# Cosines through DRAM in two bands, and every sampling step summed on TensorE

**Trace summary.** One profiled execution on the slowest core, in us unless ns is written; L12 is line 12 of the kernel. 1 busy time (PEld: TensorE's weight loads), 2 busy tenths in 40 slices (PEclk: granted clock), 3 DMA queues, 4 the chain that ended last, 5 costly groups with the idle time before them and its releaser, 6 DMA issues. The chain is left out here.

```text
span 7908.3 us, 85346 instructions
## 1 busy us (share of the span) xinstructions
PE 5044.3 (64%) x27042; PEld 3292.7 (42%) x27042; DVE 5211.7 (66%) x5473; ACT 2715.3 (34%) x5192; POOL 5220.5 (66%) x5204
## 2 busy tenths in 40 slices
PE   5676877778867667688867767688777832222222
PEld 4343335545544336555545345455544411111111
DVE  6689567679964577689954676699854664444444
ACT  2488322256622412266612412366513300000000
POOL 0000047777777777777777777777777777777776
PEclk9888988888888889888888889888888965555555
DMA  3000143343343643343343643433334533333333
GB/s 86 24 0 0 67 142 114 111 126 99 99 133 111 188 154 109 109 126 101 101 136 112 200 140 111 132 100 100 122 116 148 167 120 113 112 113 112 113 113 104
DMA packets 444579, 887.74 MB, mean 112 GB/s; under 512 B 119136, under 2 KB 269976, under 8 KB 441294
## 3 DMA queue, kind: packets, MB, share of 16 engines
q0 software_dynamic: 248832, 679.81, 29.0%
q1 hardware_dynamic: 192078, 129.65, 5.7%
q10 hardware_dynamic: 3456, 75.50, 2.4%
HBM read 761.93 MB, written 121.53 MB: 112 GB/s over the span
## 5 line engine op out<-in xcount | busy, mean ns | idle before, releaser
L716 POOL DMA_INDIRECT gathered_corners<-gather_table,metas x5184 | 5213.6, 1006 | 2669.7 <-issue 1563.7
L1507 PE MATMUL ps<-ident,weighted_corners 128*128 128x128 f32 (+1 forms) x7680 | 1181.8, 323 | 894.3 <-DVE weighted_corners L810 865.6
L1507 PEld LDWEIGHTS ps<-ident,weighted_corners 128*128 128x128 f32 (+1 forms) x7680 | 1065.4, 162 | 1067.3 <-issue 522.9
L810 DVE TENSOR_TENSOR weighted_corners<-gathered_corners,ps 128x2304 f32<-128x2304 f32 x384 | 980.8, 2554 | 594.4 <-DMA gathered_corners<-gather_table,metas 468.1
L1251 ACT COPY sampled_by_channel<-ps 128x512 f32<-128x512 f32 x576 | 335.5, 583 | 3016.4 <-PE ps L1510 1561.1
L1587 PE MATMUL ps<-region,woff 128*128 (+2 forms) x3456 | 1191.0, 503 | 66.1 <-ACT ps L1370 42.8
L1510 PE MATMUL ps<-ident,weighted_corners 128*128 128x128 f32 (+1 forms) x960 | 229.8, 397 | 1311.7 <-DVE weighted_corners L829 1169.4
L1587 PEld LDWEIGHTS ps<-region,woff 128*128 128x128 f32 x3456 | 677.0, 199 | 545.5 <-issue 93.1
L1510 PEld LDWEIGHTS ps<-ident,weighted_corners 128*128 128x128 f32 (+1 forms) x960 | 152.7, 192 | 1382.5 <-issue 1253.5
L1494 PE MATMUL ps<-sampled_by_channel,w 128*64 128x256 f32 x2880 | 624.1, 426 | 11.3 <-ACT sampled_by_channel L1252 11.3
L823 DVE TENSOR_TENSOR ps<-gathered_corners,ps 128x1152 f32<-128x1152 f32 x136 | 185.3, 1362 | 595.5 <-DMA gathered_corners<-gather_table,metas 594.1
(11 more groups left out here) (232 smaller groups left out, 7424.8 us busy)
## 6 DMA issues: line engine op xcount, KB each, us to landing
gathered_corners<-gather_table,metas POOLq DMA_INDIRECT x5184
x_after_layer<-region ACTq DMA_DIRECT2D x8, 4608.0 KB, 15.6
gather_table<-work SPq DMA_DIRECT2D x192, 192.0 KB
region<-in_x_dram ACTq DMA_DIRECT2D x12, 1536.0 KB, 8.2
region<-x_after_layer ACTq DMA_DIRECT2D x4, 4608.0 KB, 15.4
res<-x_after_layer SPq DMA_DIRECT2D x144, 128.0 KB
out_dram<-ob SPq DMA_DIRECT2D x144, 128.0 KB
metas<-indices_and_weights SPq DMA_DIRECT2D x132, 90.0 KB
```

The source lines that it names most:

```text
L716: pool.indirect_dma_start(out=G[:, s % NG, k, :], out_offset=None, in_=table, in_offset=bass.IndirectOffsetOnAxis(ap=idx[:, s * KK + k:s * ...
L810: ins = ch.after().tensor_tensor(W[:].rearrange("p q (k c) -> p q k c", c=C), Gq, w4, ALU.mult)
L1507: mm = pe.matmul(out_m, W[:, q, 128 * m:min(128 * m + 128, KK * C)], ident[:, :], start=q == 0, stop=q == 3, is_transpose=True)
```

**Old kernel.**

| what | value |
|---|---|
| measured time, median of 3 runs | 7904.91 us (7898.88 to 7907.65) |
| profiled execution | 7910.05 us, span 7908.3 us |
| busy: TensorE, VectorE, ScalarE, GpSimd | 64%, 66%, 34%, 66% of the span |
| gathers (L716) | 5184, 5213.6 us busy |
| steps weighted by L810 (phases ahead of the offsets) | 384 |
| steps weighted by L812, L814, L817 (offsets phases) | 56 |
| steps weighted by L823 to L829 (the last stage) | 136 |
| stretch 6400 to 7900 us (the last stage) | 1194 gathers, GpSimd busy 1128.54 us, granted clock 0.57 |
| stretch 4780 to 4880 us (a stage that prepares and samples) | 79 gathers, GpSimd busy 76.01 us, granted clock 0.90 |

**Computes.**

```python
def _similarity(x):
    p = _unfold3x3(x)
    c = p[:, :, KK // 2:KK // 2 + 1]
    dot = jnp.sum(c * p, axis=1)
    nc = jnp.sqrt(jnp.sum(c * c, axis=1))
    nk = jnp.sqrt(jnp.sum(p * p, axis=1))
    cos = dot / (jnp.maximum(nc, EPS) * jnp.maximum(nk, EPS))
    return jnp.concatenate([cos[:, :KK // 2], cos[:, KK // 2 + 1:]], axis=1)
...
sim = _similarity(x)
om = _conv3x3(jnp.concatenate([x, sim], axis=1), cm_weight, cm_bias)
o1, o2, m = jnp.split(om, 3, axis=1)
mask = jax.nn.sigmoid(m)
return _deform_conv(x, jnp.concatenate([o1, o2], axis=1), mask, weight, bias)
# _deform_conv: for each pixel and each of 9 taps, four corners are gathered at
# (y + dy, x + dx), weighted bilinearly and by the mask, summed, and multiplied by weight
```

**Patch.** The cosines are made in two bands of the flat layout, partitions 0 to 63 and 64 to 124. The dot products of the first band are loaded while the cosines phase is at tile 15, floored on VectorE after tile 17, made into cosines after tile 19 and stored at tile 21. The offsets phase starts once the first band is stored, and waits for the second ahead of its seventh pair of tiles. Every sampling step takes the form that only some took before: one product of all corners on VectorE into W, and the sum of the four corners by accumulating transposes on TensorE. The loop over cosine tiles on VectorE is written out.

```diff
+BAND_PIECES = ((0, 64), (64, PIECES))
+BAND_TILE, BAND_FLOOR, BAND_COSINES, BAND_STORED, BAND_PAIRS = 12, 17, 19, 21, 6
...
                 for t in range(RT):
+                    if t == BAND_TILE + 3:
+                        for e in range(2):
+                            sp.wait_ge(cos_put[e], 48 * ((BAND_TILE + 2 - e) // 2) + 48)
+                        load_dots(0)
+                    if t == BAND_STORED:
+                        store_cosines(0)
...
                 for e in range(2):
                     sp.wait_ge(cos_put[e], 24 * RT + 48)
-                piece = lambda planes: planes.rearrange("k (p f) -> p k f", f=CUT)
...
+                load_dots(1)
...
-                sp.wait_ge(cos_made, 1)
-                sp.dma_start(piece(cos_dram), dots.rearrange("p (k f) -> p k f", f=CUT)).then_inc(cos_stored, 16)
+                def between():
...
+                    store_cosines(1)
+
                 sp.wait_ge(cos_stored, 16)
                 sp.wait_ge(cst_zeroed, 1)
...
                 for q in range(PAIRS):
+                    if q == BAND_PAIRS:
+                        sp.wait_ge(cos_stored, 32)
                     load_cosines(q, q % 2)
+                    if q == 1:
+                        between()
...
-                    if sum_on_pe:
-                        v.wait_ge(transposed, g * STEPS + (s + 2))
-                        w4 = w.rearrange("p (k q) -> p q k", q=4).unsqueeze(3).to_broadcast([128, 4, KK, C])
-                        ins = ch.after().tensor_tensor(W[:].rearrange("p q (k c) -> p q k c", c=C), Gq, w4, ALU.mult)
-                    elif prepare:
-                        ch.own(ch.after().tensor_tensor(Gs, Gs, w.unsqueeze(2).to_broadcast([128, 4 * KK, C]), ALU.mult))
-                        G2 = G[:, b]
-                        ch.own(ch.after().tensor_tensor(G2[:, :, 0:2 * C], G2[:, :, 0:2 * C], G2[:, :, 2 * C:4 * C], ALU.add))
...
-                        ins = ch.after().tensor_tensor(V[:, s % 2].rearrange("p (k c) -> p k c", c=C), G2[:, :, 0:C], G2[:, :, C:2 * C], ALU.add)
-                    else:
...
+                    v.wait_ge(transposed, g * STEPS + (s + 2))
+                    w4 = w.rearrange("p (k q) -> p q k", q=4).unsqueeze(3).to_broadcast([128, 4, KK, C])
+                    ins = ch.after().tensor_tensor(W[:].rearrange("p q (k c) -> p q k c", c=C), Gq, w4, ALU.mult)
...
+                def make_cosines(band):
+                    a, b = BAND_PIECES[band]
+                    v.wait_ge(norm_root, band + 1)
+                    ch.own(ch.after().reciprocal(norm2[a:b], norm2[a:b]))
+                    d3 = dots[a:b].rearrange("p (i k f) -> p i k f", i=2, f=CUT)
+                    for i in range(2):
+                        ch.own(ch.after().tensor_tensor(d3[:, i], d3[:, i], norm2[a:b, i * CUT:(i + 1) * CUT].unsqueeze(1).to_broadcast([b - a, 4, CUT]),
+                                                        ALU.mult))
+                    ch.named(ch.after().tensor_tensor(dots[a:b], dots[a:b], norm2[a:b, 2 * CUT:], ALU.mult), cos_made, band + 1)
...
                     for m in range(5):
                         out_m = ps[:, 5, 128 * m:128 * m + 128] if m < 4 else ps[0:64, 6, 0:128]
-                        if sum_on_pe:
-                            for q in range(4):
-                                mm = pe.matmul(out_m, W[:, q, 128 * m:min(128 * m + 128, KK * C)], ident[:, :],
-                                               start=q == 0, stop=q == 3, is_transpose=True)
-                        else:
-                            mm = pe.transpose(out_m, V[:, s % 2, 128 * m:min(128 * m + 128, KK * C)], ident[:, :])
+                        for q in range(4):
+                            mm = pe.matmul(out_m, W[:, q, 128 * m:min(128 * m + 128, KK * C)], ident[:, :],
+                                           start=q == 0, stop=q == 3, is_transpose=True)
```

More of the change, by code:

```diff
@@ L78 @@
                        (3, 1): ((3, 0),), (3, 2): ((3, 1),), (3, 3): ((4, 0), (4, 1))}}
+BAND_PIECES = ((0, 64), (64, PIECES))
+BAND_TILE, BAND_FLOOR, BAND_COSINES, BAND_STORED, BAND_PAIRS = 12, 17, 19, 21, 6
+assert BAND_PIECES[0][1] * CUT + PAD2 + 1 <= (BAND_TILE * ROWS + ROWS + 2) * PAD2
+assert ((BAND_PAIRS - 1) * 2 * ROWS + 2 * ROWS + 3) * PAD2 + 3 <= BAND_PIECES[0][1] * CUT
 TAKEN_AT = {True: (5, 9), False: (3, 3)}
@@ L205, in build @@
         ob = sb("ob", [128, GN])
-        V = W[:, 0:2]
         ps = ctx.enter_context(nc.psum_tensor("ps", [128, 8, 512], F32))
@@ L614, in put_tile, with load_dots, store_cosines @@
                         sp.dma_start(dst, src).then_inc(tab_put[e], 16)
-                for t in range(RT):
+                def load_dots(band):
+                    a, b = BAND_PIECES[band]
+                    piece = lambda planes: planes.rearrange("k (p f) -> p k f", f=CUT)[a:b]
+                    sp.dma_start(norm2[a:b, 0:2 * CUT].rearrange("p (k f) -> p k f", f=CUT), piece(dots_dram[8:10, 0:PAD2 * PAD2])).then_inc(dots_loaded, 16)
+                    for k, (sy, sx) in enumerate(DIRECTIONS):
+                        shifted = sy * PAD2 + sx
+                        sp.dma_start(norm2[a:b, 2 * CUT:].rearrange("p (i k f) -> p i k f", i=2, f=CUT)[:, :, k, :],
+                                     piece(dots_dram[8:10, shifted:shifted + PAD2 * PAD2])).then_inc(dots_loaded, 16)
+                    sp.dma_start(dots[a:b].rearrange("p (k f) -> p k f", f=CUT), piece(dots_dram[0:8, 0:PAD2 * PAD2])).then_inc(dots_loaded, 16)
+                def store_cosines(band):
+                    a, b = BAND_PIECES[band]
+                    sp.wait_ge(cos_made, band + 1)
+                    sp.dma_start(cos_dram.rearrange("k (p f) -> p k f", f=CUT)[a:b], dots[a:b].rearrange("p (k f) -> p k f", f=CUT)).then_inc(cos_stored, 16)
+                for t in range(RT):
+                    if t == BAND_TILE + 3:
[4 more added lines that the diff above has]
+                        store_cosines(0)
                     g = G_COSINES + t // 12
@@ L637, in _ @@
                              tabst[:, 0, :, 0:2, :].rearrange("p i r c -> p i (r c)")).then_inc(tab_put[0], 16)
[L638 to L642, removed]
-                sp.wait_ge(cos_made, 1)
-                sp.dma_start(piece(cos_dram), dots.rearrange("p (k f) -> p k f", f=CUT)).then_inc(cos_stored, 16)
+                def between():
+                    if sample:
+                        sp.wait_ge(weighted, G_OFFSETS * STEPS + CREDIT)
+                        load_meta(G_OFFSETS + 1, (G_OFFSETS + 1) % 2)
+                        store_out(G_OFFSETS - 1)
+                        load_res(G_OFFSETS)
+                    store_cosines(1)
                 sp.wait_ge(cos_stored, 16)
@@ L791, in gathered_up_to, with weigh @@
                     return p * (GROUPS * group) + (g * group + ((OWN_GROUPS - GROUPS) * group + one * (s // NG + 1)))
-                def weigh(g, slot, s, sum_on_pe, at_once):
+                def weigh(g, slot, s, at_once):
                     b = s % NG
                     v.wait_ge(gathered[b], gathered_up_to(g, s))
-                    Gs = G[:, b].rearrange("p k (q c) -> p (k q) c", c=C)
                     Gq = G[:, b].rearrange("p k (q c) -> p q k c", c=C)
@@ L806, in weigh @@
                     w = ps[:, 4, s % at_once * 4 * KK:(s % at_once + 1) * 4 * KK]
-                    if sum_on_pe:
-                        v.wait_ge(transposed, g * STEPS + (s + 2))
-                        w4 = w.rearrange("p (k q) -> p q k", q=4).unsqueeze(3).to_broadcast([128, 4, KK, C])
-                        ins = ch.after().tensor_tensor(W[:].rearrange("p q (k c) -> p q k c", c=C), Gq, w4, ALU.mult)
-                    elif prepare:
-                        ch.own(ch.after().tensor_tensor(Gs, Gs, w.unsqueeze(2).to_broadcast([128, 4 * KK, C]), ALU.mult))
-                        G2 = G[:, b]
-                        ch.own(ch.after().tensor_tensor(G2[:, :, 0:2 * C], G2[:, :, 0:2 * C], G2[:, :, 2 * C:4 * C], ALU.add))
-                        v.wait_ge(transposed, g * STEPS + (s + (2 if g == G_OFFSETS and s == 0 else 1)))
-                        ins = ch.after().tensor_tensor(V[:, s % 2].rearrange("p (k c) -> p k c", c=C), G2[:, :, 0:C], G2[:, :, C:2 * C], ALU.add)
-                    else:
[L819 to L829, removed]
@@ L838, in finish, with steps_of @@
                               group_added, g + 2)
-                def steps_of(g, slot, steps, sum_on_pe=True, first=False, at_once=STEPS):
+                def steps_of(g, slot, steps, first=False, at_once=STEPS):
                     if sample or (isinstance(g, int) and g >= OWN):
                         for s in steps:
-                            weigh(g, slot, s, sum_on_pe, at_once)
+                            weigh(g, slot, s, at_once)
                             if s == 1 and not first:
@@ L848, in _ @@
                 if not prepare:
-                    steps_of(0, 0, (0, 1, 2, 3), False, first=True)
```

(45 more changed lines are left out.)

**Effect.** About level: a run takes 0.25% more time than it did.

The changed kernel takes 7919.17 us (median of 17 runs, 7914.78 to 7928.69) against 7900.28 us before (17 runs in the same sessions): a ratio of 1.0025, 95% interval 1.0017 to 1.0032. It is slower by 0.25%, where 7862 us had been forecast.

The account below looks back on a forecast made before the run. The prediction took the start of GpSimd's gathers plus their stream to bound the kernel. Savings of 34 + 10 + 8 - 3 = about 49 us, rounded down to 43, gave 7862 us, range 7835 to 7897 us.

Parts of the forecast that it names:

- the gathers' start and pace set the time: Whole kernel: GpSimd is never really idle from its first gather, so only an earlier start or faster pace of gathers counts.
- the new form of the steps saves about 44 us: Offsets-phase steps: 0.6 us saved in each of 56, 34 us, plus perhaps 10 of 30.0 us of waits for VectorE.
- the bands start the gathers 8 us sooner: First stage: about 16 us of TensorE's 21.43 us cosine wait back, cosines phase about 8 us longer, net 8 us.
- in the other stages the transition stays hidden behind the gathers: Stages after the first: TensorE's wait for cosines is hidden behind the gathers; only repeated products cost, about 3 us.
- the products repeated around a band cost 3 us: Stages other than the first: the repeated products cost about 3 us in all.
- the last stage would be left alike: Last stage: its 136 steps already multiply against PSUM at 1.26 us a gather, so the change should leave them alike.
- the single buffer W might hold VectorE back: Weighing on VectorE lags beyond four gather buffers in three stages, some 25 us each: about 7935 us; slower by over 0.2% 0.09.

**Why the prediction was wrong.**

The main cause: the second band's transfers have 61 partitions, and such a transfer runs at the pace of about one DMA engine and holds the queue of SyncE, which issues the transfers one after the other. In the first stage four of its loads took 8.10 us to issue (four of 64 partitions took 2.58), the transfer behind them took 8.26 us, and the busy share of the 16 DMA engines in that stretch was 0.08. Before, with all 125 partitions in one transfer, these were 3.10 us, 3.34 us and 0.40. Cut into 48 and 13 partitions, with nothing else changed, the kernel took 7848.56 us instead of 7919.17; cut into 59 and 2 it stayed slow (ratio to the kernel before 1.0038, against 0.9931). The Trainium skill states how many engines a transfer gets in "DMA: Bandwidth & Descriptors", section "Why a DMA increments its semaphore by 16 and not by 1": a DMA uses the largest number of engines up to 16 that divides the slowest dimension of both access patterns, which by that page makes 16 of 64 partitions and one of 61. The traces agree, with a share of 0.49 in the stretch of the 64 (other stores ran there too) and 0.08 in that of the 61; they show the share, and not which engines worked.

Where the 71 us between the two come from is read off the gathers, which run without a break otherwise. With the cut the first gather starts 18.8 us earlier (1065.4 against 1084.2 us), 31.6 us of waits for indices go, and waits of gathers for VectorE fall by 19.8 us (24.4 to 4.6): 70.2 us, and the last gather starts 70.5 us earlier (7829.8 against 7900.3 us). Why VectorE is waited for less is not shown. Some 3 of the 18.8 us are not the cut's: in that profile the cosines phase itself began 2.9 us earlier (first store of dot products at 958.98 against 961.90 us), ahead of everything that differs.

Point by point:

- That the gathers' start and pace set the time: right. In every run the time followed the first gather, the gathers' busy time and their waits.
- That the new form of the steps saves about 44 us (34 of blocked gathers, 10 of waits): right in direction and nearly in size. With the steps alone the kernel took 7864.52 us, 38 us less than before. All of it is the gathers' busy time, down by 39.7 us from 5213.6; the 10 us of waits were not saved there (33.0 us for VectorE; before it was 30.0 behind one line, which the prediction counted, and 5.1 behind another). In the changed kernel these waits are 24.4 us. A rule that fits is in the Trainium skill, "GPSIMD Engine Reference", "Specifications": GpSimd shares its SBUF interfaces with VectorE and meets contention from instructions with two SBUF inputs. The traces agree: a gather under such an instruction took 2.11 us, under one that reads PSUM 0.95 us.
- That the bands start the gathers 8 us sooner, with 16 us of TensorE's wait for the cosines back less 8 us of a longer cosines phase: this step failed, in the 16. The phase grew by about what was put (10.1 us to its last loads). But of TensorE's wait only 4.4 us came back (16.99 us, 21.43 before), because the first band's cosines, stored long before, could not be loaded past the second band's transfers. The sum had no term for what those transfers cost by their shape. The first gather came 7.8 us later, counted from the phase's first store. With the transfers cut into 48 and 13 TensorE's wait was 4.75 us, 16.7 less than before, and the first gather came 8.1 us earlier by the same count. So the idea and its size were right, and its partition count was not.
- That in the other stages the transition stays hidden behind the gathers, but for 3 us of products: this step failed as well, and it is the larger error. It looked at the cosines, and not at what else stands in the same queue. The load of the next group's indices is issued from SyncE too, and was late in three stages, 31.6 us in all. Moving that load ahead of the cosine loads alone gave 7916.96 us, no gain to speak of: it still stood behind the held transfers, its waits fell only to 23.0 us, and the gathers' waits for VectorE grew to 42.8 us.
- That the products repeated around a band cost 3 us: too little. The gathers' busy time with bands and new steps is 15.6 us above that with the new steps alone (5189.5 against 5173.9), and with the bands alone 18.7 us above the kernel before. In the changed kernel 8 gathers waited for two tiles' products in a row and took 29.5 us over 0.95 us each, partly in place of shorter delays; that the products are the reason is read from the trace and not isolated by a run. It stayed when the partitions were put right (7 gathers, 24.9 us), so it is no part of those 71 us.
- That the last stage would be left alike: right. Between 6400 and 7800 us both kernels ran 1121 gathers, 1.25 us each. (The 1.26 us of the prediction came from a stretch that reached some 8 us beyond the last gather.)
- That the single buffer W might hold VectorE back, the strongest way to a slower time: it did not happen. With the steps alone the gathers' waits for VectorE did not grow (33.0 us against 35.1).

Altogether: the bands alone cost 53 us (7955.93 against 7902.83), the steps alone save 38, and the sum of 15 is near the 19 us measured (7919.17 against 7900.28). With the partition count mended, the bands turn from a cost into a gain of 16 us on top of the steps (7848.56 against 7864.52).

**What to carry to other kernels.**

When a transfer is cut, look at the partition counts of the parts as much as at their bytes: a part of 61 or 59 partitions cost this kernel more than the whole of 125 did (8.10 and 7.85 us for four loads, against 3.10). Then ask what else is issued from the same queue behind it, since a slow transfer delays everything there, also loads that a saturated engine needs at a fixed time. And where one engine paces the kernel, read its own list of waits before and after: here it named the culprit's victim (the indices) at once, and the issue times of the queue named the culprit.

**What the runs showed of the hardware.**

- A slow transfer is not seen at its own issue alone: the transfer issued next, of an ordinary shape, took 8.26 us in the first stage and 11.41 us in the third to issue, where it took 0.36 us in the first stage behind transfers of 48 and 13 partitions and 3.34 us behind one of 125.
- A gather that starts as VectorE begins a run of instructions with two SBUF operands ends only after the whole run: it took 4.19 us beside eight of them (3.81 us together), 2.11 us beside one of 1.36 us, and 0.95 us undisturbed.
- Twenty transposes a step instead of five did not slow the last stage, though the granted clock there was only 0.66 (0.57 before): from 6400 to 7800 us there were 1121 gathers in either kernel.
